# An audio tower on one core: slots ordered by place, products of ones on TensorE, an early Gelu table and new instruction orders

**Trace summary.** One profiled execution on the slowest core, in us unless ns is written; L12 is line 12 of the kernel. 1 busy time (PEld: TensorE's weight loads), 2 busy tenths in 40 slices (PEclk: granted clock), 3 DMA queues, 4 the chain that ended last, 5 costly groups with the idle time before them and its releaser, 6 DMA issues.

```text
span 405.6 us, 7830 instructions
## 1 busy us (share of the span) xinstructions
PE 374.2 (92%) x2650; PEld 323.4 (80%) x2650; DVE 336.5 (83%) x890; ACT 225.7 (56%) x426; POOL 139.9 (35%) x198
## 2 busy tenths in 40 slices
PE   2999989999999999999999999999999699999990
PEld 1777868898888888988888888887887589989880
DVE  3577777978898899889897989899799875889893
ACT  4535448915993489438953796278557933680000
POOL 6101020103065406640464037411623601008783
PEclk9999999999999999999999999999999969999997
DMA  8795020011002100210021000100000081251135
GB/s 217 187 238 213 1 80 4 2 40 45 0 2 59 46 2 2 57 47 0 2 60 43 1 2 19 31 17 2 20 2 0 18 171 28 60 138 28 33 73 139
DMA packets 22599, 21.58 MB, mean 53 GB/s; under 512 B 4883, under 2 KB 19561, under 8 KB 22127
## 3 DMA queue, kind: packets, MB, share of 16 engines
q1 hardware_dynamic: 18590, 18.30, 17.2%
q0 software_dynamic: 2880, 2.35, 2.5%
q10 hardware_dynamic: 1088, 0.42, 0.4%
HBM read 14.40 MB, written 6.62 MB: 52 GB/s over the span
## 4 chain that ended last, share of the span: by engine, by line
issue 29%; PE 25%; POOL 18%; DVE 15%; ACT 4%; DMA 4%; SPq 3%; POOLq 1%; DVEq 0%; ACTq 0%
POOL slot_x L588 3%; PE psC L1074 3%; SPq L434 3%; PE psB L1049 3%; PE psB L1051 3%; PE psB L1050 3%; POOL h L612 2%; DVE h2b L1584 2%; DVE qm L1673 2%; POOL dx L520 2%; POOL place L579 2%; POOL idx_s L581 2%; POOL A L612 2%; PE psC L1165 1%; DMA A<-slot_y,idx_g 1%
## 5 line engine op out<-in xcount | busy, mean ns | idle before, releaser
L1049 PE MATMUL psB<-W2h,h1l 128*125 128x512 f32 x192 | 78.0, 406 | 1.0 <-DVE h1l L1575 0.9
L1051 PE MATMUL psB<-W2h,h1h 128*125 128x512 f32 x192 | 75.7, 394 | 0.0
L1050 PE MATMUL psB<-W2l,h1h 128*125 128x512 f32 x192 | 75.6, 394 | 0.0
L1049 PEld LDWEIGHTS psB<-W2h,h1l 128*125 128x125 f32 x192 | 35.6, 185 | 9.2 <-DVE h1l L1575 2.0
L1051 PEld LDWEIGHTS psB<-W2h,h1h 128*125 128x125 f32 x192 | 35.6, 185 | 8.9
L1050 PEld LDWEIGHTS psB<-W2l,h1h 128*125 128x125 f32 x192 | 35.7, 186 | 7.2
L1584 DVE TENSOR_TENSOR h2b<-psB,b2r 125x512 f32<-125x512 f32 x48 | 32.5, 686 | 9.6 <-PE psB L1051 9.5
L667 ACT ACTIVATE h<-psA,b1c 128x376 f32<-128x376 f32 x64 | 35.1, 569 | 9.2 <-PE psA L1022 9.2
L528 POOL TENSOR_TENSOR sg<-euler,sg 125x6 f32<-125x6 f32 x8 | 10.7, 1338 | 79.2 <-DVE sg L1598 79.2
L678 ACT ACTIVATE h2b<-h2b 125x512 f32<-125x512 f32 x48 | 29.9, 629 | 11.5 <-DVE h2b L1584 11.4
L1020 PE MATMUL psA<-xTl,W1h 128*128 128x376 f32 x64 | 25.5, 399 | 10.2 <-POOL rank L498 6.6
(11 more groups left out here) (250 smaller groups left out, 955.5 us busy)
## 6 DMA issues: line engine op xcount, KB each, us to landing
xTf<-in_x_t SPq DMA_DIRECT2D x16, 187.5 KB, 2.7
xt<-in_x SPq DMA_DIRECT2D x8, 336.0 KB
slot_x<-eb_parts SPq DMA_DIRECT2D x2, 960.0 KB, 13.6
basef<-in_L_tok_W SPq DMA_DIRECT2D x1, 1024.0 KB, 7.3
ewT<-in_expert_t SPq DMA_DIRECT2D x1, 1024.0 KB, 9.4
ewf<-slot_x SPq DMA_DIRECT2D x2, 480.0 KB, 6.6
h2b<-slot_x SPq DMA_DIRECT2D x2, 480.0 KB, 8.4
slot_y<-h SPq DMA_DIRECT2D x4, 240.0 KB, 2.5
```

What stands on the lines that cost most here:

```text
L1049: mm(ps, lo, W2h[:, k, :], start=k == 0, stop=False)
L1050: mm(ps, hi, W2l[:, k, :], start=False, stop=False)
L1051: last = mm(ps, hi, W2h[:, k, :], start=False, stop=k == HK - 1)
```

**Timings so far.**

| what | before |
|---|---|
| median of three runs | 408.37 us (407.68 to 408.4) |
| profiled execution | 407.53 us, span 405.6 us |
| PE busy | 374.2 us (92%) |
| DVE busy | 336.5 us (83%) |
| ACT busy | 225.7 us (56%) |
| POOL busy | 139.9 us (35%) |
| granted TensorE clock, mean of the span | 0.984 |
| granted clock, 320 to 330 us | 0.74 |
| granted clock, 330 to 340 us | 0.92 |
| granted clock, 390 to 406 us | 0.81 |

**Reference program.**

```python
h1 = gelu(x @ W1 + b1)                      # tokens: 128 -> 512
h2 = gelu(h1 @ W2 + b2)                     # 512 -> 512
lens = sigmoid(h2 @ W3 + b3); lens = lens / sum(lens) * 375
h = warp(x, lens)                           # 750 -> 375 tokens, a product with weights from cumsum(lens)
xn = rmsnorm(layernorm(h)) * norm_w
q, k, v = split(xn @ w_qkv)                 # 8 heads of 64, 8 memory keys and values are joined to k and v
q = softmax(q, over channels) / 8; k = softmax(k, over tokens)
h = h + rmsnorm((k.T @ v applied to q) @ w_out + b_out) * out_norm_w
xf = layernorm(h)
route = argmax(softmax(xf @ switch_w.T + switch_b))   # one of 16 experts
pos = place of the token among those of its expert, in the order of tokens
y = xf @ expert_w[route].T + expert_b[route] if pos < 225 else xf
out = h + y * max(softmax)
```

**Change tried.** Slot number `place * 16 + expert` takes the place of `expert * 240 + place`, so that one load or store of slots moves 8 or 4 experts' slots of one place in one piece. TensorE runs 14 products of a 128x128 tile of ones at its start (`WARM_UP`) and 14 more (`FILLERS`, in `keep_clock`) behind the last keys of row 6; their results are not used. ScalarE applies Gelu to one column of ones before its first copy. The split of W1 is done in two halves, with the low part of the first tokens between them, and TensorE waits for the halves where it uses them. SyncE loads the second row's turned tokens before the first row's tokens, and waits for W2 in between. The waits for the late weights (`setup`) move on every engine. The order of calls in `opening`, `step` and `ending` is rewritten on GpSimd, ScalarE, TensorE and VectorE; `...` stands for parts left out, which are moves of the same kind.

```diff
@@ -345,6 +346,8 @@
         WIDE = TP // 16 * 16
 
         HALVES = (0, 1)
+        FILLERS = 14
+        WARM_UP = 14
...
@@ -419,10 +422,11 @@
             sp.dma_start(W2f, W2.rearrange("(k p) n -> p k n", p=128)).then_inc(s_w2, 16)
             for dst, src in ((b2r, b2.partition_broadcast(TP)), (W3r, W3.rearrange("h o -> (o h)").partition_broadcast(TP))):
                 sp.dma_start(dst, src).then_inc(s_w3, 16)
+            load_turned(1, 0)
+            sp.wait_ge(s_w2, 16)
             load_tokens(0, None)
             sp.wait_ge(s_zero, 2)
             load_next_tokens(0, None)
-            load_turned(1, 0)
             for dst, src in ((b3r[:], b3.partition_broadcast(TP)),
                              (nwc[:], norm_w.rearrange("a b c -> c (a b)")), (Wqf, w_qkv),
                              (mk[:], mem_kv[0].rearrange("(p a) d n -> (a d) p n", a=2)),
...
@@ -455,15 +459,17 @@
             after(sp, c_z, LAST, TJ)
             sp.wait_ge(s_ebl, 2)
             for i in range(2):
-                part = slot_x[i * 8 * ROOM:(i + 1) * 8 * ROOM].rearrange("(e s) c -> s e c", s=ROOM)
-                sp.dma_start(sx_a[:, 8 * i:8 * i + 8, :], part[0:TS]).then_inc(s_sx[i], 16)
-                sp.dma_start(sx_b[:, 8 * i:8 * i + 8, :], part[TS:ROOM]).then_inc(s_sx[i], 16)
+                of = slice(8 * i, 8 * i + 8)
+                part = slot_x[0:SLOTS].rearrange("(s e) c -> s e c", e=E)[:, of]
+                sp.dma_start(sx_a[:, of, :], part[0:TS]).then_inc(s_sx[i], 16)
+                sp.dma_start(sx_b[:, of, :], part[TS:ROOM]).then_inc(s_sx[i], 16)
             for i in range(4):
-                part = slot_y[i * 4 * ROOM:(i + 1) * 4 * ROOM].rearrange("(e s) c -> s e c", s=ROOM)
+                of = slice(4 * i, 4 * i + 4)
+                part = slot_y.rearrange("(s e) c -> s e c", e=E)[:, of]
                 outputs_taken(sp, 2 * i)
                 outputs_taken(sp, 2 * i + 1)
-                sp.dma_start(part[0:TS], ya[:, 4 * i:4 * i + 4, :]).then_inc(s_yst, 16)
-                sp.dma_start(part[TS:ROOM], yb[:, 4 * i:4 * i + 4, :]).then_inc(s_yst, 16)
+                sp.dma_start(part[0:TS], ya[:, of, :]).then_inc(s_yst, 16)
+                sp.dma_start(part[TS:ROOM], yb[:, of, :]).then_inc(s_yst, 16)
             for n, b in enumerate(ROW_ORDER):
                 sp.wait_ge(s_res, n + 1)
...
@@ -474,6 +480,7 @@
         @block.gpsimd
         def _(pool):
 
+            pool.memset(ones[:], 1.0).then_inc(s_ones, 1)
...
             pool.memset(v[:, KJ - 1, :], 0.0).then_inc(s_zero, 1)
             pool.memset(kT[:, KJ - 1, :], 0.0).then_inc(s_zero, 1)
-            pool.memset(ones[:], 1.0).then_inc(s_csel, 1)
             pool.memset(ones_b[:], 1.0).then_inc(s_csel, 1)
-            pool.wait_ge(s_csel, 3)
+            pool.wait_ge(s_ones, 1)
+            pool.wait_ge(s_csel, 2)
 
             pool.affine_select(out=tri[:], in_=ones[0:TP, 0:TP], compare_op=ALU.is_ge, fill=0.0, base=-1,
...
@@ -568,9 +575,9 @@
                     after(pool, c_sct, prev, 48)
                     after(pool, c_idx, prev, 9)
                 after(pool, c_keep, b, 1)
-                pool.tensor_scalar(place[:, 0], rm[:], -float(ROOM), float(SLOTS - 1), ALU.mult, ALU.add).then_inc(c_idx.sem, 1)
+                pool.tensor_scalar(place[:, 0], pos[:], float(E), None, ALU.mult).then_inc(c_idx.sem, 1)
                 after(pool, c_idx, b, 1)
-                pool.tensor_tensor(place[:, 1], place[:, 0], pos[:], ALU.add).then_inc(c_idx.sem, 1)
+                pool.tensor_tensor(place[:, 1], place[:, 0], rm[:], ALU.subtract).then_inc(c_idx.sem, 1)
                 after(pool, c_idx, b, 2)
                 pool.tensor_tensor(place[:, 2], place[:, 1], tok[:], ALU.subtract).then_inc(c_idx.sem, 1)
                 after(pool, c_idx, b, 3)
...
@@ -866,57 +872,58 @@
                 gelu1(0, None, 1, 2)
                 x_hi_next(0)
                 gelu1(0, None, 1, 3)
+                gelu1(1, 0, 0, 0)
+                h1_upper(0, None, 1)
                 gelu2(0, 0)
-                setup()
-                h1_upper(0, None, 1)
-                gelu1(1, 0, 0, 0)
                 gelu2(0, 1)
                 gelu1(1, 0, 0, 1)
                 gelu1(1, 0, 0, 2)
+                gelu1(1, 0, 0, 3)
                 gelu2(0, 2)
-                gelu1(1, 0, 0, 3)
+                h1_upper(1, 0, 0)
                 gelu2(0, 3)
-                h1_upper(1, 0, 0)
                 gelu2(0, 4)
                 gelu2(0, 5)
                 gelu1(1, 0, 1, 0)
+                gelu2(1, 0)
                 gelu1(1, 0, 1, 1)
                 gelu1(1, 0, 1, 2)
                 gelu1(1, 0, 1, 3)
-                gelu2(1, 0)
+                x_hi_next(1)
                 h1_upper(1, 0, 1)
                 take_h(0, None)
-                x_hi_next(1)
+                xn_hi(0, None)
+                setup()
+                memory_keys(0, 0)
                 gelu2(1, 1)
-                xn_hi(0, None)
...
@@ -1005,6 +1011,8 @@
 
             act.dma_start(W1f[:], W1).then_inc(s_w1, 16)
             act.dma_start(b1c[:], b1.rearrange("(k p) -> p k", p=128), allow_slow_non_contiguous=True).then_inc(s_b1, 16)
+            act.wait_ge(s_ones, 1)
+            nc.scalar.activation(h1[:, 0, 0, 0:1], ones[:, 0:1], ACT.Gelu)
             for i in range(2):
                 x_hi(0, None, i)
             act.wait_ge(s_b1, 16)
@@ -1023,6 +1031,8 @@
 
             def layer1(b, prev, i, k):
                 n = i * HK + k
+                if prev is None and i == 0 and k % 2 == 0:
+                    pe.wait_ge(s_prep, 2 + k // 2)
                 after(pe, c_xtl, b, i + 1)
                 if n >= 2:
                     after(pe, c_g1, b, n - 1)
...
@@ -1222,6 +1232,11 @@
 
                 pe.wait_ge(s_wr, 16 * N_WR)
                 pe.wait_ge(s_const, N_CONST)
+
+            def keep_clock():
+
+                for i in range(FILLERS):
+                    mm(psA[0][:, G + 1:G + 129], ones[:], ones[:], start=True, stop=True)
 
             def expert_tokens(p):
...
@@ -1289,31 +1304,30 @@
             def step(m, f, k, r):
                 if m is not None:
                     layer1(m, before(m), 0, 0)
+                if k is not None:
+                    k_transposed(k, before(k), 0)
+                if m is not None:
                     layer1(m, before(m), 0, 1)
-                if k is not None:
-                    k_transposed(k, before(k), 0)
-                if m is not None:
                     layer1(m, before(m), 0, 2)
                 if k is not None:
                     k_transposed(k, before(k), 1)
+                    k_transposed(k, before(k), 2)
                 if m is not None:
                     layer1(m, before(m), 0, 3)
                     layer1(m, before(m), 1, 0)
                 if k is not None:
-                    k_transposed(k, before(k), 2)
+                    context(k, before(k))
...
                 queries(PRIOR, PRIOR - 1, 2)
-                positions(PRIOR - 1, PRIOR)
+                keys(PRIOR, PRIOR - 1, 2)
                 layer2(LAST, PRIOR, 4)
-                keys(PRIOR, PRIOR - 1, 2)
                 layer2(LAST, PRIOR, 5)
                 keys(PRIOR, PRIOR - 1, 3)
+                keep_clock()
                 k_transposed(PRIOR, PRIOR - 1, 0)
                 k_transposed(PRIOR, PRIOR - 1, 1)
                 k_transposed(PRIOR, PRIOR - 1, 2)
...
@@ -1540,9 +1552,11 @@
                 dense(LAST, 14)
                 dense(LAST, 15)
 
+            pe.wait_ge(s_ones, 1)
+            for i in range(WARM_UP):
+                mm(psC[3][:, 0:128], ones[:], ones[:], start=True, stop=True)
             pe.wait_ge(s_ident, 1)
             pe.wait_ge(s_const, 2)
-            pe.wait_ge(s_prep, 2)
             pipeline(opening, step, ending)
 
 
...
@@ -1575,6 +1589,8 @@
                 vec.tensor_tensor(h1l[:, :, i, :], h1[:, :, i, :], h1h[:, :, i, :], ALU.subtract).then_inc(c_h1l.sem, 1)
 
             def bias2(b, prev, j):
+                if prev is None and j == 0:
+                    dve.wait_ge(s_w3, 32)
                 after(dve, c_l2, b, j + 1)
 
                 if j >= 4:
...
@@ -1896,91 +1912,97 @@
             def step(m, f, k, r):
                 if f is not None:
                     dot3(f, before(f), 4)
+                    dot3(f, before(f), 5)
+                if k is not None:
+                    key_sum(k, before(k))
+                if f is not None:
+                    minus_z(f, before(f))
+                if k is not None:
+                    query_sum(k, before(k))
+                if f is not None:
+                    scan(f, before(f))
+                if k is not None:
+                    query_norm(k, before(k))
+                if m is not None:
+                    h1_lower(m, before(m), 0)
+                if f is not None:
+                    lengths(f, before(f))
                 if r is not None:
                     probability(r, before(r))
```

(154 more changed lines are left out.)

253 lines of the change are left out of this document (120 added, 133 removed).

**Forecast.** The prediction took TensorE, busy 39.49 of 40 us, to set the pace mid-run, with VectorE close behind. It summed 408.4 - 1.0 (loop) - 1.5 (opening) - 2.0 (last rows) = 403.9 us, range 400.5 to 407.5.

**Outcome.** Run time went down by 1.5%.

The median fell from 408.02 us (four runs, 406.5 to 408.4) to 401.12 us (four runs, 400.56 to 401.73). The ratio is 0.9846 with a 95% interval of 0.9818 to 0.9875. The profiled execution after has a span of 398.6 us, 7.0 us less than before.

A forecast was written before the change was run, and what follows sets the result against it.

The forecast's parts named there:

- The loop's term: In the loop's middle, new orders return at most 0.51 us in 40, about 3 us overall; 1.0 us taken.
- The opening's term: In the opening, the early Gelu table load and warm-up products shorten VectorE's 1.80 us wait for ScalarE; 1.5 us taken.
- The step on the last rows: In the last rows, fourteen products fill TensorE's wait, hold the clock up and speed context products and transposes: 2.0 us.
- The tail: After the last store of slots, eighteen gathers on GpSimd run one after another; this stretch only moves with its start.
- The rival: In the loop, VectorE's new orders make TensorE wait 1 us more in each of six rows; about 412 us; slower 0.13.

**Why the prediction was right in sum and wrong in its parts.**

The forecast was 403.9 us, 4.5 us less than before, and the kernel took 401.12 us against 408.02. The range held the time, but the parts did not come as told. That the sum came near is luck in part: the loop gave several times its term, the last rows nothing of theirs, and the two errors partly cancel.

**The main cause is the new order of calls in the loop on all engines together.** With only the loop's orders put back the kernel took 404.96 instead of 401.12 us, and the time from one row to the next went from 40.97 back to 41.83 us (41.81 before). Between the marks of row 0 and row 7 (VectorE's first step behind a row's layers) that put back 3.97 of the 4.28 us gained there. With TensorE's new order alone, and the other engines' old ones, the old kernel took 424.14 us: TensorE's products then wait for copies that ScalarE makes later. Whether the new orders of VectorE and GpSimd are needed as well was not run. The rest of the 6.9 us lies in the opening and behind the last store of slots.

**The loop's term was mis-sized: 1.0 us forecast.** Four turns of the loop between rows 1 and 5 gave 3.58 us, and from row 5 to row 7 another 1.16 us were gained. The step that failed is the bound: 0.51 us idle in a 40 us window was read as all that orders could return, 3 us in the loop; a turn of 41.81 us returned 0.84 us. TensorE's busy time hides waits here. Its products of 376 columns start 0.17 us apart but are drawn 0.33 us long, so about 0.16 us of a wait behind one of them count as busy. In one turn before, starts of instructions lie about 1.1 us too far apart at three places, of which only 0.47 us are shown as idle; after, 0.38 us are left at one place. The places are a product of layer 1 behind transposes that waited for a Gelu, another one that waited likewise, and the last product of the keys, which waited for a copy by ScalarE.

**The opening's term, 1.5 us, was of the right size at row 0 and then partly given back.** The prediction took VectorE's wait of 1.80 us ahead of the first low halves of layer 1 as the bound and let the early table load and the warm-up products shorten it. Row 0 left its layers 1.65 us earlier, row 1 1.19 us. The size is luck in part. The low halves began 2.27 us earlier (12.10 instead of 14.37 us), more than the bound, as VectorE's split of W2, which ends just ahead of them, began 0.39 us earlier too (8.63 instead of 9.02 us); part of this was lost again when the first products of layer 2 ran at half clock. Of the two means the warm-up products showed no gain of time: without them the kernel took 400.76 us. They bring layer 2 forward by 0.68 us (13.88 instead of 14.56 us), but row 0 came at 36.88 us with them and at 36.63 us without. A small gain isn't ruled out, as four other runs with the same opening had row 0 at 35.20 to 36.92 us. The wait of 1.80 us is gone with them and 0.89 us without them. Of what is left the early table load, the loads' order and the later waits for weights were not told apart.

**The step on the last rows failed: 2.0 us for the clock, nothing measured.** The prediction let fourteen products of ones fill TensorE's wait, hold the clock up and so shorten the context products and the transposes. The clock did stay up in the profiled execution and the context products fell from 2.76 to 1.62 us; but without the fillers they took 1.62 us too, and with them 2.53 and 2.67 us in two other runs (loop orders put back, slots by expert). So the fillers are not shown to be what shortened them. They are also longer than forecast, 3.29 us instead of 2.7: the price of 0.19 us was that of a transpose in a slow stretch, and each filler shows as two rows of about 0.12 us at full clock.

The path from the last row's sigmoid input to its warp took 10.34 us before and 10.25 us after, and without the fillers the kernel took 401.0 us. The place is set by VectorE and GpSimd: after the fillers and transposes TensorE idles 2.46 us for VectorE's sigmoid. GpSimd's power for that sigmoid takes 2.50 us instead of 1.37, beside a product of VectorE. The new order puts GpSimd's differences of the last row right behind the power, and beside them VectorE's next step takes 1.51 us instead of 0.11. With only the differences moved back ahead of the scatter, that step took 0.17 us, TensorE idled 0.93 us, the stretch took 8.92 us and the kernel 399.02 us. So about 1.3 us that the last rows could have gained went into VectorE's step beside GpSimd's differences.

The Trainium skill, in "SBUF — State Buffer" under "Who interferes with whom", says that VectorE and GpSimd share a pair of ports with an exclusive lock: a VectorE instruction with two inputs in SBUF contends with a GpSimd instruction that reads SBUF, a `tensor_scalar` can enter a two-port mode and then contends with GpSimd, and whoever issues first holds the pair for its whole instruction while the other blocks. This trace agrees: the power starts at 318.10 us and ends 1.22 us after VectorE's product is over at 319.38, near the 1.33 us that it takes in most other rows, and VectorE's step ends with the differences at 322.1 us. The mode in which that step ran is not shown by the trace.

**The tail moved by more than its start.** The prediction let the gathers and stores behind the last store of slots only shift. That store came 5.57 us earlier, the end 7.0 us. The landing of the last gather fell from 5.72 to 4.51 us, which is 1.21 of the 1.43 us between. With the slots back in their old layout it took 4.84 us, and with GpSimd's differences moved, in the new layout, 5.32 us, so the layout isn't shown to be the cause; what sets it stays open.

**The rival did not come.** It had VectorE's new orders make TensorE wait 1 us more in each of six rows, and about 412 us; its own terms (six such waits, no gain from the clock, half of the opening's 1.5 us lost) add up to 413.65 us, or 412.65 us with the loop's 1.0 us kept. VectorE, busy for 35.6 of 40 us, made TensorE wait nowhere in the loop by more than before. That a wrong order can cost as much shows in the run with TensorE's order alone, 3.9% slower, where TensorE waits for ScalarE.

**What to carry to other kernels.**

- Read a full TensorE by the starts of its instructions, not by its idle column: compare the distance of two starts at a place with the distance at a place that surely has no wait, and sum over one turn.
- Change a schedule of several engines as a whole; here one engine's part of it alone cost more than the whole gives.
- Before filling an idle place to hold the clock, look at which engine ends the wait behind it. If that is another one, faster products only wait longer; and look whether GpSimd and VectorE run side by side there.

**What the runs showed of the hardware.**

The granted clock did not follow the fillers or the warm-up in a simple way. With fillers in place, but slots by expert, the 48 context products took 2.67 us on the chain, as slow as before, in a window (320 to 330 us) with a clock of 0.83; with fillers in the kernel after they took 1.62 us at 1.00, though TensorE idled 2.46 us ahead of them in both. Without fillers they took 1.62 us, and the half-clock stretch lay under the transposes ahead of them.

The same opening with the same warm-up ran layer 2's first products at a mean of 0.72 from 15 to 20 us in two profiled executions (the kernel after and the one without fillers) and at 1.00 in three. Idle time ahead of layer 2 does not sort them: with slots by expert TensorE idled 1.20 us in the middle of layer 1 and 0.99 us ahead of layer 2, longer than in the kernel after, and stayed at 1.00. Nor does the clock alone set row 0: it came at 36.65 us there, where the split of W2 began only at 9.18 us instead of 8.63, and at 35.71 us with the differences moved, where it began at 8.46 us.
